# A graph network with expert layers on one core: the last expert layer over gathered blocks, counts reduced in parts, and old sums scaled on ScalarE

## The chip, the cores and the metric

The kernel runs on one core of a Trainium2 chip. The metric is the device time of one execution in microseconds (us). One program holds the whole network; all its intermediate values stay in on-chip memory or in scratch tensors in device memory.

## What is computed

`x` has 3125 rows of 256. Four times a graph layer and a feed-forward layer are added to it, each on the normalised `x`. Three of these eight layers matter here.

```python
# L0 graph layer: attention over 53125 edges, grouped by destination
m = segment_max(score, col); ex = exp(score - m[col])
agg = segment_sum(ex / segment_sum(ex, col)[col] * msg[edge], col)
# L2 graph layer
alpha = tanh(sum(h[row] * h[col], axis=1))
out = segment_sum(h[col] * alpha, row) / clip(segment_sum(1, row), 1)
x = x + 0.1 * h + 0.9 * out
# L3 feed-forward layer: 8 experts, 2 of them count for each row
top_vals, top_idx = top_k(xn @ Wr + br, 2)      # xn: layernorm * gamma + beta
w = softmax(top_vals)                           # spread over 8 columns, zero elsewhere
for e in range(8):
    h = gelu(xn @ W1[e] + b1[e])                # 256 -> 512
    y = y + (h @ W2[e] + b2[e]) * w[:, e]       # 512 -> 256
```

## The kernel before

Rows are cut into T = 25 tiles of 128 (the last is padded). `R.x`, the normalised `R.xn` and its transpose `R.xt` stay in on-chip memory. Each step of a layer is a `Stage` with its own semaphores and a barrier of all engines at its end, so that stages follow one another and a gain in one stage is not hidden by another. Within a stage each engine has its own program, and semaphores order them. A float32 matmul shows as two MATMUL and two LDWEIGHTS records; a float32 transpose shows as one of each.

**The last experts** (`experts`, called by `l3_ffn`). For each tile and each of the 8 experts TensorE makes the hidden values (L573: 8 matmuls of 128 columns, 16 records), ScalarE applies Gelu (L622), TensorE multiplies by the second matrix (L588: 4 matmuls of 256 columns, 8 records), and VectorE adds the result, scaled by the gate, to `R.x` (L651). All 200 pairs are computed, also the 150 whose gate is zero. SyncE loads all weights in front (L545 to L549), and nobody starts before they are there. The output is stored by the next stage (L150).

**The L2 graph layer** (`similarity_gnn`). For each destination tile, the products with all 25 tiles are made in 7 groups of `JG`, six of 4 tiles and one of 1 tile: TensorE makes dot products (L1779), ScalarE takes tanh (L1813), VectorE multiplies by the edge counts `cnt` (L1834), TensorE sums weighted rows into `po` (L726). After the last group VectorE adds the counts of all 25 tiles in one reduction over 3200 elements per partition (L1839); TensorE turns that into a column of `po` with a matmul with ones (L1793), and only then signals `out_ready`. TensorE itself waits for `out_ready` before it frees `cnt` and starts the next tile; VectorE divides and adds (L1844 to L1850). SyncE loads the counts of the tile after next when a slot is freed (L1761).

**The first edge loop** (`hgt_edges`, L0 graph layer). 512 edges sorted by destination form a block; there are 128 blocks, driven by `each_block` in groups of 8 unrolled blocks. A running maximum per destination is kept, so that the sums of a destination tile have to be scaled when the maximum rises. For block i, TensorE masks scores (L2857, two halves), spreads queries (L2794), spreads maxima (L2818), makes one-hot matrices (L2807, L2810) and adds up (`add_up`, L2828, for block i-1); VectorE takes the maxima (L2961), multiplies (L2939), reduces (L2946), and merges block i-1: it multiplies the old sums of the tile by the correction (L2979), waits for TensorE's sums, adds the degree column (L2983), and adds the sums (L2984). ScalarE makes the one-hot matrices (L2893, L2896), two exponentials, and scales the gathered rows (L2887). POOL gathers the rows of a block (L2776, four DMAs). TensorE and VectorE read the tile numbers of the next group into registers at the head of each group; ScalarE reads none. The last graph layer has a like loop, `gat_edges`, in which ScalarE already scales the old sums (L1531).

## Time and profile before

| | us |
|---|---|
| median of 2 runs | 9955.17 (9925.31 to 9985.02) |
| the profiled execution | 9953.71 |
| its span, first to last instruction | 9951.7 |

The profile comes from that one execution. Its first part gives the busy time of each engine, the second cuts the span into 40 equal slices. A timeline row gives the start, the duration (of a run of like instructions, their common extent), engine, line, operands and count, and in brackets how long the engine had been idle and what released it. A row of the waits gives the total, how often, and the longest. A windows row gives the length of a stretch, then busy time and count for TensorE matmuls, weight loads, VectorE, ScalarE and POOL, the granted TensorE clock as a share of full speed, the share of the DMA engines and their GB/s.

### The profile page before, as it was taken

How to read it: one execution, taken by the hardware profiler on the slowest of the kernel's cores; microseconds unless marked ns; L12 is line 12 of the kernel's file. 1: busy time of each engine (PE TensorE's matmuls, PEld its weight loads, DVE VectorE, ACT ScalarE, POOL GpSimd, SP SyncE). 2: the span in 40 equal slices, each digit the busy share in tenths (PEclk: the TensorE clock that was granted, in tenths of full speed). 3: DMA queues.
4: the chain of work that ended last, by engine and by line, in shares of the span. 5: the costliest groups of instructions: out<-in, count | busy, mean ns of one | idle time of the engine just before them, and what ended most of it. 6: DMA issues, size and time to landing. Idle time of an engine off the chain costs nothing. (4 is left out here: it accounts for less than half of the span.)

```text
span 9951.7 us, 152971 instructions
## 1 busy us (share of the span) xinstructions
PE 8089.8 (81%) x39091; PEld 5788.6 (58%) x39092; DVE 5304.1 (53%) x13642; ACT 4303.5 (43%) x13895; POOL 3760.6 (38%) x3839
## 2 busy tenths in 40 slices
PE   4886888874566497778888979799979989995999
PEld 2333444444555375357776658666656656663998
DVE  4426777756777501213444651377757767775111
ACT  0025666631111022111115653487767867773333
POOL 3764333304666372000005530266545636651000
PEclk9997777787877698769885559877777877775999
DMA  1044444441111031002111120133433333332000
GB/s 34 13 187 139 108 111 109 111 185 19 0 0 0 11 119 57 0 17 53 53 46 13 12 24 0 42 93 90 87 82 87 94 67 99 91 88 52 0 0 13
DMA packets 464761, 598.86 MB, mean 60 GB/s; under 512 B 250003, under 2 KB 369174, under 8 KB 454680
## 3 DMA queue, kind: packets, MB, share of 16 engines
q0 software_dynamic: 207360, 355.64, 16.9%
q1 hardware_dynamic: 257176, 240.85, 7.5%
q14 instruction: 161, 1.32, 0.0%
q8 instruction: 64, 1.05, 0.0%
HBM read 478.91 MB, written 117.31 MB: 60 GB/s over the span
## 5 line engine op out<-in xcount | busy, mean ns | idle before, releaser
L1436 POOL DMA_INDIRECT l3g_e_rows<-l3g_rows,l3g_e_records x1536 | 1487.6, 968 | 930.7 <-PE l3g_e_sums L1506 472.5
L1506 PE MATMUL l3g_e_sums<-l3g_e_rows,l3g_e_one_hot 128*128 128x260 f32 x3072 | 1157.2, 542 | 3.4 <-ACT l3g_e_rows L1554 2.5
L1583 DVE TENSOR_REDUCE l3g_e_block_max<-l3g_e_masked 128x2 f32<-128x1024 f32 x768 | 903.2, 1217 | 122.7 <-PE l3g_e_masked L1495 111.6
L1506 PEld LDWEIGHTS l3g_e_sums<-l3g_e_rows,l3g_e_one_hot 128*128 128x128 f32 x3072 | 777.2, 264 | 209.9 <-issue 21.5
L449 POOL DMA_INDIRECT edge_counts<-l0f_experts_total,l0f_experts_idx x416 | 642.4, 1544 | 411.0 <-issue 253.1
L1554 ACT ACTIVATE l3g_e_rows<-l3g_e_rows 128x64 f32<-128x64 f32 x3072 | 775.4, 335 | 12.5
L2776 POOL DMA_INDIRECT l0g_edges_rows<-hgt_rows,l0g_edges_records x512 | 485.2, 948 | 734.5 <-PE l0g_edges_sums L2828 605.2
L1454 PEld LDWEIGHTS l3g_e_spread<-l3g_dst_max,l3g_e_one_hot_turned 128*128 128x128 f32 x3072 | 424.9, 214 | 228.8 <-issue 228.4
L2887 ACT ACTIVATE l0g_edges_rows<-l0g_edges_rows 128x64 f32<-128x64 f32 x2048 | 514.4, 334 | 4.2
L1454 PE MATMUL l3g_e_spread<-l3g_dst_max,l3g_e_one_hot_turned 128*128 x3072 | 459.0, 276 | 41.1 <-ACT l3g_e_one_hot_turned L1559 22.6
L622 ACT ACTIVATE l0f_experts_hT<-l0f_experts_ph,l0f_experts_b 128x128 f32<-128x128 f32 x400 | 125.3, 364 | 815.2 <-PE l0f_experts_ph L573 815.2
L902 POOL DMA_INDIRECT edge_records<-se_records,se_positions x416 | 403.9, 971 | 167.5 <-issue 126.2
L460 PE MATMUL l0f_experts_pk<-ident,l0f_experts_key_wide 128*128 128x128 f32 x420 | 94.4, 365 | 456.8 <-DVE l0f_experts_key_wide L477 456.8
L1495 PE MATMUL l3g_e_masked<-l3g_e_codes_turned,row_codes 32*128 32x512 bf16 x1536 | 453.1, 419 | 0.0
L1531 ACT ACTIVATE xn_all<-xn_all,l3g_e_correction x1536 | 405.5, 337 | 71.1 <-issue 64.5
L1436 POOL DMA_INDIRECT l2f_e_rows<-l2f_rows,l2f_e_records x352 | 332.2, 944 | 268.9 <-PE l2f_e_sums L1506 165.4
L573 PE MATMUL l3f_experts_ph<-xt_all,l3f_experts_w 128*128 (+1 forms) x3200 | 394.9, 277 | 45.9 <-ACTq L616 45.9
L573 PEld LDWEIGHTS l3f_experts_ph<-xt_all,l3f_experts_w 128*128 128x128 f32 x3200 | 387.5, 193 | 64.8 <-ACTq L616 46.0
L622 ACT ACTIVATE l3f_experts_hT<-l3f_experts_ph,l3f_experts_b 128x128 f32<-128x128 f32 x800 | 228.7, 369 | 450.3 <-PE l3f_experts_ph L573 450.3
L651 DVE SCALAR_TENSOR_TENSOR x_all<-l3f_experts_py,gates,x_all 128x256 f32 x200 | 96.7, 484 | 608.9 <-PE l3f_experts_py L588 608.9
L488 DVE SCALAR_TENSOR_TENSOR l0f_experts_same<-l0f_experts_pk,l0f_experts_key,l0f_experts_earlier 128x512 f32<-128x512 f32 x416 | 310.4, 746 | 185.9 <-POOLq L454 185.9
L1834 DVE TENSOR_TENSOR l2g_weights<-l2g_tanh,l2g_cnt 128x512 f32<-128x512 f32 (+1 forms) x175 | 111.1, 635 | 526.6 <-ACT l2g_tanh L1813 424.6
(746 smaller groups left out, 17768.1 us busy)
## 6 DMA issues: line engine op xcount, KB each, us to landing
hgt_rows<-l0g_r_rows SPq DMA_DIRECT2D x25, 2064.0 KB
edge_counts<-l0g_ap_zeros SPq DMA_DIRECT2D x25, 1600.0 KB
l1g_cnt<-edge_counts SPq DMA_DIRECT2D x25, 1600.0 KB
l2g_cnt<-edge_counts SPq DMA_DIRECT2D x25, 1600.0 KB
l3g_e_rows<-l3g_rows,l3g_e_records POOLq DMA_INDIRECT x1536
l3g_rows<-xn_all SPq DMA_DIRECT2D x15, 650.0 KB
l3g_e_records<-edge_records SPq DMA_DIRECT2D x384, 24.0 KB
l0g_edges_rows<-hgt_rows,l0g_edges_records POOLq DMA_INDIRECT x512
```

What stands on the lines that cost most here:

```text
L449: self.nc.gpsimd.indirect_dma_start(out=self.table[:, :], in_=self.total[:, b, a:a + 1], in_offset=None, compute_op=ALU.add, out_offset=ba ...
L573: ins = nc.tensor.matmul(ph[:, e % 2, h * P:(h + 1) * P], w1s[:, e, c, h * P:(h + 1) * P], R.xt[:, c, ds(i * P, P)], start=(c == 0), stop= ...
L902: self.nc.gpsimd.indirect_dma_start(out=self.rec[:, :], in_=self.recs[:, c, :], in_offset=None, out_offset=bass.IndirectOffsetOnAxis(ap=se ...
L1436: nc.gpsimd.indirect_dma_start(out=Gt[:, k, a, 0:ROW_W], out_offset=None, in_=S.table[:, :], in_offset=bass.IndirectOffsetOnAxis(ap=recs[: ...
L1454: ins = nc.tensor.matmul(pd[:, a * 8:(a + 1) * 8], hotT[:, k % ROWS4, a * P:(a + 1) * P], S.dn[:, ds(t, 1), :].rearrange("p a c -> p (a c) ...
L1495: ins = nc.tensor.matmul(pu[:, h, :], R.codes[:, h, :], zt[:, k % 2, :], start=True, stop=True)
L1506: ins = nc.tensor.matmul(po[:, 0:HF1], hot[:, k % ROWS4, a], Gt[:, k, a, 0:HF1], start=(a == 0), stop=(a == CHUNKS - 1))
L1531: ins = nc.scalar.activation(a[:, h], a[:, h], ACT.Copy, scale=corr[:, k % ROWS4, h:h + 1])
L1554: ins = nc.scalar.activation(r, r, ACT.Copy, scale=Gt[:, k, a, h * (F + 1) + F:(h + 1) * (F + 1)])
L1583: nc.vector.tensor_reduce(tm[:, k % 2, 2 * half:2 * half + 2], pu[:, 2 * half:2 * half + 2, :], AX_X, ALU.max).then_inc(max_read, 1)
L2776: nc.gpsimd.indirect_dma_start(out=Gt[:, k, a, 0:HGT_W], out_offset=None, in_=S.table[:, :], in_offset=bass.IndirectOffsetOnAxis(ap=recs[: ...
L2887: ins = nc.scalar.activation(r, r, ACT.Copy, scale=rows_of(k)[:, a, h, F:F + 1])
```

## The change

1. **Last experts over gathered blocks.** `sparse_experts` takes the place of `experts` in `l3_ffn`. Rows go to a scratch tensor. VectorE works out for each of the two choices of a row its place in a list sorted by expert, where each expert's part is padded to 128. 50 pairs of one-hot matrices (`hot_low`, `hot_high`) and matmuls turn the places into a list of row numbers and gates. Then 56 blocks of 128 places (`expert_blocks`: (2 x 3125 + 8 x 127) // 128) are computed: POOL gathers the rows of a block, 4 buffers ahead; TensorE transposes them (`turn`, 2 transposes), multiplies by the first matrix of the block's expert (`layer1`, 2 matmuls of 512 columns), transposes the hidden values (`turn_hidden`, 4), multiplies by the second (`layer2`, 4 matmuls of 256 columns). ScalarE copies both transposes back and applies Gelu (512 elements); VectorE adds the bias, and adds and scales the result, which SyncE stores. The number of the expert is read into registers of TensorE and VectorE every 8 blocks. When all results are stored, POOL gathers the two results of each row, 50 gathers over 8 buffers, and VectorE adds them to `R.x`. Both bias tensors are loaded spread over 128 partitions (16 KB and 8 KB each). All of this is straight-line code, without a loop.
2. **Counts in parts.** In `similarity_gnn` VectorE reduces the counts of 8 tiles after groups 1, 3 and 5; TensorE adds the three parts and the last tile's counts with four matmuls with ones.
3. **Degree column with the sums.** In `hgt_edges` the degree is column 261 of the sums, added by the one addition; it is copied out once at the end (`hgt_finish`), and one clearing of it goes.
4. **ScalarE scales the old sums** in `hgt_edges`: four ACTIVATE of 65 columns at the head of ScalarE's step (`rescale`), instead of one multiplication on VectorE. ScalarE now reads tile numbers too.

The diff, cut:

```diff
@@ -675,6 +675,343 @@
+    HC = H // P
+    NB = expert_blocks(E)
+    GR = 4
+    GA = 8
+    rows = nc.dram_tensor(name + "_rows", [NP, D], F32).ap()
+    results = nc.dram_tensor(name + "_results", [(NB + 1) * P, D], F32).ap()
...
+                sp.dma_start(rows.rearrange("(t p) d -> p t d", p=P), R.xn[:]).then_inc(stored, 16)
+                for e in range(E):
+                    sp.dma_start(w1s[:, e], w1[e].rearrange("(c p) h -> p c h", p=P)).then_inc(loaded, 16)
+                    sp.dma_start(w2s[:, e], w2[e].rearrange("(c p) d -> p c d", p=P)).then_inc(loaded, 16)
...
+                sp.wait_ge(const, 3)
+                sp.dma_start(results[NB * P:(NB + 1) * P, :], none[:]).then_inc(none_stored, 16)
+                for b in range(NB):
+                    sp.wait_ge(scaled, b + 1)
+                    sp.dma_start(results[b * P:(b + 1) * P, :], yo[:, b % 4]).then_inc(y_stored[b % 4], 16)
...
+                pool.wait_ge(listed_all, 1)
+                for b in range(NB):
+                    if b >= GR:
+                        pool.wait_ge(turned, b - GR + 1)
+                    nc.gpsimd.indirect_dma_start(
+                        out=gx[:, b % GR], out_offset=None, in_=rows[:, :],
+                        in_offset=bass.IndirectOffsetOnAxis(ap=order[:, b:b + 1], axis=0)).then_inc(x_gathered[b % GR], 16)
+                for k in range(4):
+                    pool.wait_ge(y_stored[k], 16 * ((NB - 1 - k) // 4 + 1))
+                pool.wait_ge(none_stored, 16)
+                for j in range(2 * T):
+                    t, s = back(j)
+                    if j >= GA:
+                        pool.wait_ge(added, j - GA + 1)
+                    nc.gpsimd.indirect_dma_start(
+                        out=ga[:, j % GA], out_offset=None, in_=results[:, :],
+                        in_offset=bass.IndirectOffsetOnAxis(ap=at_i[:, s, t:t + 1], axis=0)).then_inc(returned[j % GA], 16)
...
+                    pe.wait_ge(hot_made, j + 1)
+                    nc.tensor.matmul(pl[:, 0:2 * NB], hot_low[:, j % 4], hot_high[:, j % 4].rearrange("p a b -> p (a b)"),
+                                     start=(j == 0), stop=(j == 2 * T - 1)).then_inc(listed, 1)
+                pe.wait_ge(loaded, 16 * (2 * E + 2))
...
+                    e = experts_of(pe, chosen, b)
+                    pe.wait_ge(x_kept, b + 1)
+                    if b >= 2:
+                        pe.wait_ge(biased, b - 1)
+                    for c in range(NC):
+                        ins = nc.tensor.matmul(ph[:, b % 2, 0:H], xT[:, b % 2, c],
+                                               w1s[:, e, c, :].rearrange("p a h -> p (a h)"),
+                                               start=(c == 0), stop=(c == NC - 1))
+                    ins.then_inc(hidden, 1)
...
+                for s in range(NB + 3):
+                    if s < NB:
+                        turn(s)
+                    if 0 <= s - 1 < NB:
+                        layer1(s - 1)
+                    if 0 <= s - 3 < NB:
+                        layer2(s - 3)
+                    if 0 <= s - 2 < NB:
+                        turn_hidden(s - 2)
...
+                for s in range(NB + 2):
+                    if s < NB:
+                        keep(s)
+                    if 0 <= s - 2:
+                        keep_hidden(s - 2)
+                    if 0 <= s - 1 < NB:
+                        activate(s - 1)
...
+                for j in range(2 * T):
+                    t, s = back(j)
+                    if j >= 4:
+                        dve.wait_ge(listed, j - 3)
+                    nc.vector.tensor_scalar(hot_low[:, j % 4], lane[:], low[:, s, t:t + 1], None, ALU.is_equal)
+                    nc.vector.tensor_scalar(hot_high[:, j % 4, 0], lane[:, 0:NB], high[:, s, t:t + 1], token[:, t:t + 1],
+                                            ALU.is_equal, ALU.mult)
+                    nc.vector.tensor_scalar(hot_high[:, j % 4, 1], lane[:, 0:NB], high[:, s, t:t + 1],
+                                            got[:, s, 1, t:t + 1], ALU.is_equal, ALU.mult).then_inc(hot_made, 1)
...
+                for j in range(2 * T):
+                    t, s = back(j)
+                    dve.wait_ge(returned[j % GA], 16 * (j // GA + 1))
+                    if s:
+                        dve.wait_ge(added, j)
+                    nc.vector.tensor_tensor(R.x[:, t], R.x[:, t], ga[:, j % GA], ALU.add).then_inc(added, 1)
@@ -704,7 +1041,7 @@
-    experts(nc, R, "l3f_experts", 8, 2 * D, A["L3_ffn_W1"], A["L3_ffn_b1"], A["L3_ffn_W2"], A["L3_ffn_b2"], False)
+    sparse_experts(nc, R, "l3f_experts", 8, 2 * D, A["L3_ffn_W1"], A["L3_ffn_b1"], A["L3_ffn_W2"], A["L3_ffn_b2"])
...
@@ -1736,7 +2073,7 @@
-        counted = st.sb("counted", [P, 2, P])
+        counted = st.sb("counted", [P, 2, 3, P])
...
@@ -1789,8 +2126,10 @@
-                    pe.wait_ge(count_ready, jt + 1)
-                    nc.tensor.matmul(po[:, b, D:D + 1], counted[:, b], R.ones[:, 0:1], start=True, stop=True
+                    pe.wait_ge(count_ready, jt * 3 + 3)
+                    for n in range(3):
+                        nc.tensor.matmul(po[:, b, D:D + 1], counted[:, b, n], R.ones[:, 0:1], start=(n == 0), stop=False)
+                    nc.tensor.matmul(po[:, b, D:D + 1], cnt[:, b, T - 1], R.ones[:, 0:1], start=False, stop=True
                                      ).then_inc(out_ready, 1)
                     pe.wait_ge(out_ready, jt + 1)
...
@@ -1836,8 +2175,10 @@
                         dve.wait_ge(weighed, n + 1)
                         dve.sem_inc(th_free, 1)
-                    nc.vector.tensor_reduce(counted[:, b], cnt[:, b].rearrange("p t n -> p n t"), AX_X, ALU.add
-                                            ).then_inc(count_ready, 1)
+                        if q % 2:
+                            nc.vector.tensor_reduce(counted[:, b, q // 2],
+                                                    cnt[:, b, JG[q - 1][0]:hi].rearrange("p t n -> p n t"), AX_X, ALU.add
+                                                    ).then_inc(count_ready, 1)
...
@@ -2887,7 +3228,17 @@
+                def rescale(i, k, t):
+                    a = S.acc[:, ds(t, 1)].rearrange("p a h f -> p (a h) f")
+                    act.wait_ge(corrected, i + 1)
+                    act.wait_ge(merged, i + 1)
+                    for h in range(HEADS):
+                        ins = nc.scalar.activation(a[:, h], a[:, h], ACT.Copy, scale=corr[:, k % RING, h:h + 1])
+                    ins.then_inc(rescaled, 1)
+
                 def one(i, k, q, at, tile):
+                    if live(at, -1):
+                        rescale(i - 1, (k - 1) % RING, tile(-1))
...
@@ -2914,7 +3265,7 @@
-                each_block(nc, act, S, 5, None, one)
+                each_block(nc, act, S, 5, 0, one)
...
@@ -2973,16 +3324,10 @@
                 def merge(i, k, t):
-                    a = S.acc[:, ds(t, 1)].rearrange("p a h f -> p (a h) f")
-                    dve.wait_ge(corrected, i + 1)
-                    dve.wait_ge(merged, i + 1)
-                    ch.link(nc.vector.tensor_tensor(a, a, corr[:, k % RING].unsqueeze(2).to_broadcast([P, HEADS, F + 1]),
-                                                    ALU.mult))
+                    dve.wait_ge(rescaled, i + 1)
                     dve.wait_ge(summed, i + 1 + RING)
-                    n = R.deg[:, ds(t, 1)]
-                    nc.vector.tensor_tensor(n, n, po[:, HF1:HF1 + 1], ALU.add)
-                    nc.vector.tensor_tensor(a, a, po[:, 0:HF1].rearrange("p (h f) -> p h f", h=HEADS), ALU.add
-                                            ).then_inc(merged, 1)
+                    s = S.sums[:, ds(t, 1)].rearrange("p a w -> p (a w)")
+                    nc.vector.tensor_tensor(s, s, po[:, 0:HF1 + 1], ALU.add).then_inc(merged, 1)
```

## Rows read from the trace of the kernel before

**Rows 1.** The profile's page: the granted TensorE clock in 40 slices, in tenths.
```profile
PEclk9997777787877698769885559877777877775999
```

**Rows 2.** Windows: first edge loop, L2 graph layer, loads and loop of the last experts.
```profile
839.00:2080.00 1241.00, 1004.78 (x5135) 610.69 (x5133) 922.12 (x2266) 812.74 (x2782) 459.58 (x485) 0.74 0.40 107
4471.00:5215.00 744.00, 622.24 (x3768) 578.72 (x3768) 290.21 (x324) 95.37 (x173) 0.00 (x0) 0.90 0.20 53
...
9180.00:9206.00 26.00, 0.00 (x0) 0.00 (x0) 0.00 (x0) 0.00 (x0) 0.00 (x0) 0.50 1.01 315
...
9206.00:9937.00 731.00, 728.97 (x4875) 669.79 (x4875) 116.19 (x275) 260.82 (x825) 0.00 (x0) 1.00 0.00 0
...
9937.00:9951.70 14.70, 0.00 (x0) 0.00 (x0) 0.00 (x0) 0.00 (x0) 0.00 (x0) 0.59 0.65 218
```

**Rows 3.** Timeline of the last experts: first load, one period, last addition.
```profile
9177.91 0.39 SPq L545 DMA_DIRECT2D l3f_experts_w<-in_L_ffn_W_dram  x1
...
9604.62 1.60 PEld L588 LDWEIGHTS l3f_experts_py<-l3f_experts_w,l3f_experts_hT 128*128 128x128 f32 x8
...
9606.24 1.97 PEld L573 LDWEIGHTS l3f_experts_ph<-xt_all,l3f_experts_w 128*128 128x128 f32 x16
...
9608.13 1.60 PEld L588 LDWEIGHTS l3f_experts_py<-l3f_experts_w,l3f_experts_hT 128*128 128x128 f32 x8
...
9935.54 0.42 DVE L664 TENSOR_TENSOR x_all<-x_all,l3f_experts_pb 128x256 f32 x1
```

**Rows 4.** Timeline of VectorE in the gates of the last experts.
```profile
9164.26 0.37 DVE L358 TENSOR_TENSOR l3f_gates_greater<-l3f_gates_values 128x200 f32<-128x200 f32 x1
9164.55 0.36 DVE L359 TENSOR_TENSOR l3f_gates_equal<-l3f_gates_values 128x200 f32<-128x200 f32 x1
```

**Rows 5.** Timeline of the first edge loop's start: gathers back to back, first use.
```profile
809.21 0.95 POOL L2776 DMA_INDIRECT l0g_edges_rows<-hgt_rows,l0g_edges_records  x1 [0.30 <-issue]
...
810.46 0.95 POOL L2776 DMA_INDIRECT l0g_edges_rows<-hgt_rows,l0g_edges_records  x1 [0.30 <-issue]
...
812.99 1.29 DVE L2939 TENSOR_TENSOR l0g_edges_rows<-l0g_edges_queries,l0g_edges_rows 128x512 f32<-128x512 f32 x2 [7.23 <-DMA l0g_edges_rows<-hgt_rows,l0g_edges_records]
```

**Rows 6.** Timeline of the last layernorm: ten float32 transposes.
```profile
9105.88 1.99 PEld L235 LDWEIGHTS l3f_ln_pt<-ident,xn_all 128*128 128x128 f32 x10 [65.19 <-DVE xn_all L223]
```

**Rows 7.** Timeline of the L2 graph layer: the end of one tile, the next one's start.
```profile
4817.28 0.60 ACT L1813 ACTIVATE l2g_tanh<-l2g_ps 128x512 f32<-128x512 f32 x1 [2.92 <-PE l2g_ps L1779]
4817.91 0.69 DVE L1834 TENSOR_TENSOR l2g_weights<-l2g_tanh,l2g_cnt 128x512 f32<-128x512 f32 x1 [2.82 <-ACT l2g_tanh L1813]
...
4819.25 2.32 PE L726 MATMUL l2g_po<-xn_all,l2g_weights 128*128 128x256 f32 x10
...
4820.20 5.53 DVE L1839 TENSOR_REDUCE l2g_counted<-l2g_cnt 128x128 f32<-128x3200 f32 x1
...
4825.78 0.38 PE L1793 MATMUL l2g_po<-ones,l2g_counted 128*128 128x1 f32 x2 [4.20 <-DVE l2g_counted L1839]
...
4826.56 5.22 PEld L1779 LDWEIGHTS l2g_ps<-xt_all 128*128 128x128 f32 x32 [0.48 <-issue]
```

**Rows 8.** Waits of the first edge loop, 839 to 2080 us.
```profile
ACT l0g_edges_one_hot_turned L2893 <- PE l0g_edges_turns L2810: 317.1, 124, 5.8
...
DVE deg L2983 <- PE l0g_edges_sums L2828: 50.6, 51, 3.8
...
PE l0g_edges_queries L2794 <- issue: 36.5, 15, 2.6
...
DVE deg L2983 <- DVE xn_all L2979: 14.5, 68, 0.2
```

**Rows 9.** Timeline of the first edge loop: one merge on VectorE.
```profile
1204.66 0.44 DVE L2979 TENSOR_TENSOR xn_all<-xn_all,l0g_edges_correction 128x260 f32 x1
...
1205.38 0.42 DVE L2984 TENSOR_TENSOR xn_all<-xn_all,l0g_edges_sums 128x260 f32 x1
```

**Rows 10.** Groups of the page: ScalarE's scaling of old sums in the last graph layer.
```profile
L1531 ACT ACTIVATE xn_all<-xn_all,l3g_e_correction x1536 | 405.5, 337 | 71.1 <-issue 64.5
```

251 lines of the change are left out of this document (246 added, 5 removed).

## The prediction

> **What bounds the kernel now.** I read the page first, then windows by stage, then the timeline and the waits inside the three stages that the change touches. The stages are separated by barriers, so each stage's own length is what counts, and the busy shares of the whole span say little. The slices show that the granted clock moves between its two levels, 1.2 and 2.4 GHz, all along the span, and is at the upper one at the end [rows 1]. The windows [rows 2] give three different pictures.
>
> The last experts are bound by TensorE without a gap: 729 of 731 us busy, clock 1.00. One period of tile and expert is 9608.13 - 9604.62 = 3.51 us [rows 3], and 200 of them make 702 us. From the first load (9177.9) to the last addition (9936.0) it is 758 us. The L2 graph layer takes 744 us for 25 tiles, 29.8 us each, with TensorE busy 84% and the clock at 0.90. At the end of each tile TensorE finishes its sums and then stands 4.2 us until VectorE's reduction of 5.53 us is through [rows 7]. The first edge loop takes 1241 us for 128 blocks, 9.7 us each; no engine is full (TensorE 81%, VectorE 74%, ScalarE 65%), the clock is 0.74, and the work goes round a ring of waits in which sometimes VectorE and sometimes TensorE is late.
>
> **Part 1, the last experts.** The old loop does 200 x 12 matmuls; the new one does 56 x 6 wider ones and 56 x 6 transposes. The new stage has four stretches in series.
>
> *Head, 55 us.* SyncE moves 3.3 MB of rows out, then 8.4 MB of weights and 3.1 MB of spread biases in. TensorE waits for all of them. At 218 GB/s for the rows (the rate of the final store, which has the same shape) and 315 GB/s for the loads [rows 2] this is 15 + 37 = 52 us, and 2 for landing, 54. Beside it VectorE builds the list: about 62 small operations and 50 x 3 for the one-hot matrices. Operations of 200 columns start every 0.29 us [rows 4]. The small ones at that: 18 us; the 150, narrower, between nothing and 0.29 each, so 0 to 43; I take 0.19, near the row, 28. List and first gather (3.8 us, below) come to 50 us. The two run side by side, so 55; ends 46 and 70.
>
> *Blocks, 279 us.* The old period moves 16 x 128 + 8 x 256 = 4096 columns in 3.51 us. A block's two layers move 4 x 512 + 8 x 256, again 4096 columns with fewer weight loads: 3.5 us. Six transposes are 768 columns: 0.66 us at that rate; ten of them took 1.99 us where the clock was low [rows 6], so six would be 1.2. With 0.3 for the hand-offs (an estimate from the small gaps in the old loop, which it is nearest to) a block is 4.5 us, ends 4.2 and 5.0. 56 x 4.5 = 252. The order hides the rest: ScalarE has two copies and a Gelu per block, each at most 0.60 us long, VectorE a bias addition of 0.69 us and two shorter operations (both by the 512-column rows of rows 7), so both are under 2 us of 4.5. What they produce is asked for a step later. The gathers run 4 ahead and POOL can start one every 1.25 us [rows 5], so they hide too; if that cover went, each block would show 3.8 us. Not hidden are TensorE's register reads: reading a group of tile numbers cost 36.5 / 15 = 2.4 us in the edge loop [rows 8]; here 7 times, 17 us. After a pause the clock is low for a while: 32 dot products took 5.22 us where two groups at the upper level take 2 x 1.89 = 3.78 [rows 3, 7], 1.4 us, 7 times, 10 us.
>
> *Drain, 5 us*: last second layer, scaling, store (estimate; the gather's landing is the nearest row).
>
> *Return, 66 us.* Only when the last result is stored does POOL start 50 gathers, at 810.46 - 809.21 = 1.25 us each. A gather that started at 809.21 was used at 812.99, 3.8 us later [rows 5]. 49 x 1.25 + 3.8 + 0.4 = 65.5. Eight buffers are 10 us deep, more than 3.8, so VectorE's additions hide. Rows are half as long as in that trace, so it is hardly more; below, transfers without POOL's issue cost would give perhaps 40.
>
> Sum 55 + 279 + 5 + 66 = 405 against 758: **353 us less**; ends 258 and 413.
>
> **Part 2, counts in parts.** A part covers 1024 elements instead of 3200: 5.53 x 1024 / 3200 = 1.8 us. VectorE stands 2.8 us before each 512-column product [rows 7], so the parts after groups 1 and 3 hide. The one after group 5 ends at about 18.60 + 1.8 = 20.4; the last small product then ends at 20.7 instead of 20.1, still within TensorE's sums of group 5, whose ten records run from 19.25 to 21.57. So the pause of 4.2 us goes. What is late next is TensorE itself: four count matmuls instead of one, six more records of 0.12 (one dot product, 1.97 / 16) to 0.2 us, 0.8 us, and then the wait for `out_ready`, as before 0.78 us from count to next dot product. That short pause stays. If it is short enough for the clock to stay up, another 1.4 us per tile comes back. 4.2 + 1.4 - 0.8 = 4.8 us, times 25: **120 us less**. If the clock still falls, 4.2 - 1.2 = 3.0, 75 us. Upper end: a clock of 0.90 over 29.8 us is 3 us of lost speed, 4.2 + 3.0 - 0.7 = 6.5, 160 us.
>
> **Parts 3 and 4, the first edge loop.** On VectorE the multiplication, its link and the degree addition go: 1205.38 - 1204.66 = 0.72 us per block [rows 9]. Whether that shortens the block depends on what VectorE finds next, TensorE's sums. Of the merges listed, 68 waited only for VectorE's own multiplication, 51 waited for the sums, 1.0 us on average [rows 8]. The 68 gain 0.72, the 51 only the small addition, 0.1. Scaled to 128 blocks: 73 x 0.72 + 55 x 0.1 = 58 us. A faster VectorE makes TensorE late more often; I take **45 us less**. Upper end 128 x 0.72 = 92. The price is on ScalarE: four operations at 405.5 / 1536 = 0.26 us [rows 10], 1.06 us per block, and a register read per group. Behind them is queued the making of the one-hot matrices, for which ScalarE now stands 317.1 / 124 = 2.6 us waiting for TensorE [rows 8]. The scaling fits in that. At a group's head 2.4 + 1.06 exceeds it by 0.9; 16 times, -15 us as lower end. The merge of the block before, for which the scaling waits, is done by then.
>
> **Sum.** 353 + 120 + 45 = 518. The profiled execution took 9953.7 us, 2.0 more than its span, and the median of the runs is 9955.2, so the two stand for each other: 9953.7 - 518 = **9,436 us**.
>
> **Rivals.**
> 1. *The clock stays down in the new expert stage.* For: it had 1.00 only in a loop without any gap, while the edge loop with its many hand-offs has 0.74 [rows 2]. Against: here TensorE is the only late engine, and at the lower level it would be fuller still. Price: at 1.2 GHz the 4.2 us of work become 8.4, a block 8.7, 56 x 8.7 + 17 = 504, the stage 630, the total 9953.7 - 128 - 165 = 9,661; with the clock at 0.75, 5.9 a block, 9,504. The Trainium skill has a rule that speaks for this rival: "TensorE: Matmul & The Clock Gate", Part 4: PE-mode transpose, says that transposes do not count as TensorE activity for the faster clock in the way matmuls do, and six of a block's twelve operations are transposes. No row here shows transposes alone at length; the clock was 0.50 in the stretch of the ten, but TensorE was mostly idle there.
> 2. *Only the expert stage gives.* The L2 clock still falls at each tile, and the edge loop is held by TensorE's sums: 353 + 75 + 0, 9,526. For: the 0.78 us pause remains, and 51 merges already wait for sums.
> 3. *The blocks run one after another, slower than before.* If each block's chain were not overlapped (gather 3.8, transposes, copy, layer at the lower clock, bias, Gelu, transposes, copy, layer, scaling, result), with about 3.5 us for each layer at 1.2 GHz, 1.2 for transposes, 3.7 for ScalarE's and VectorE's six operations and 1.8 for nine hand-offs of 0.2, it is 17.5 us: 56 x 17.5 + 55 + 71 = 1106, 348 more, less 165: 10,137. It decides from (758 + 165 - 126) / 56 = 14.2 us per block. Against: all buffers are double or fourfold, and the order places each wait a step behind its producer.
>
> **How the numbers follow.** The forecast as said 0.70, rival 1 0.12, rival 2 0.15, rival 3 0.03. The range is 9,350 to 9,570: below by part 1's better end (60 less) and some of the clock in part 2; above by rival 2 and the half-way case of rival 1; the rest of rivals 1 and 3 and the far low ends are left out. A change of 2% is about what a measurement of this kernel can tell from none; 9,755 is that bound, and only rival 3 and mishaps not foreseen lie above it: faster 0.95, same 0.02, slower 0.03.
>
> **What would show it.** In the profile after: first block transpose some 55 us after the first load; 4.5 us per block at clock near 1.00; seven pauses of TensorE of 2.4 us; 50 gathers at 1.25 us. In the L2 layer 25 us per tile and no wait of TensorE on a reduction. In the edge loop no L2979 partner on VectorE, most merges waiting for sums, 9.35 us per block. It is wrong if blocks take over 6 us, if the head is set by the list (over 60 us), or if the edge loop does not get shorter.

## The result, and the profile after

The changed kernel takes 9306.8 us (2 runs, 9290.9 to 9322.7) against 9955.2: ratio 0.935, 95% interval 0.921 to 0.949. A later set of five runs of the same code beside nine of the kernel before gave 0.9338 (0.9317 to 0.9359). The forecast of 9,436 us had the sign, and most of the size, but the time lies 129 us under it, and 43 us under the lower end of its range, 9,350. The profiled execution took 9322.7 us, span 9321.0, so 630.7 us of span are gone.

The windows after, for the three stages, columns as in [rows 2]: first edge loop, L2 graph layer, then head, blocks and return of the last experts.

```profile
839.00:1998.00 1159.00, 956.93 (x5140) 592.83 (x5138) 855.26 (x2010) 929.53 (x3293) 459.20 (x486) 0.77 0.44 114
4419.00:4987.00 568.00, 553.45 (x3795) 517.47 (x3794) 283.07 (x361) 92.65 (x168) 0.00 (x0) 1.00 0.26 66
8943.00:8995.80 52.80, 33.50 (x104) 26.12 (x104) 47.29 (x223) 0.00 (x0) 2.41 (x4) 0.50 0.82 286
8995.80:9230.60 234.80, 232.74 (x1008) 162.42 (x1008) 81.53 (x166) 79.44 (x169) 50.62 (x54) 0.99 0.21 62
9234.00:9299.10 65.10, 0.00 (x0) 0.00 (x0) 21.27 (x50) 0.00 (x0) 47.27 (x50) 0.50 0.35 101
```

Against [rows 2], the clock of the L2 layer is 1.00 where it was 0.90, the blocks have 0.99, and that of the edge loop rose a little. Stage by stage, from first to last instruction of the same kind in both profiles:

| stretch | before | after | less | forecast |
|---|---|---|---|---|
| last experts | 758 | 357 | 401 | 353 |
| L2 graph layer | 761 | 610 | 151 | 120 |
| first edge loop | 1249 | 1167 | 81 | 45 |
| all others | | | -3 | 0 |

The first line ends with the last addition. The store of the output behind it takes 22 us after and 16 before, so the two experts stages differ by 395 us up to the end of the span; those 6 us are in the last line.

The timeline of the last experts after, which answers to [rows 3, 5]:

```profile
8991.78 0.21 DVE L981 COPY l3f_experts_gate<-3f_experts_hidden_turned 128x56 f32<-128x56 f32 x1
...
8992.83 1.01 POOL L801 DMA_INDIRECT l3f_experts_gathered<-l3f_experts_rows,l3f_experts_order  x1 [49.78 <-DVEq L982]
...
8995.85 0.66 PE L833 MATMUL l3f_experts_turned<-ident,l3f_experts_gathered 128*128 128x128 f32 x2 [4.99 <-DMA l3f_experts_gathered<-l3f_experts_rows,l3f_experts_order]
...
9101.32 0.60 PE L853 MATMUL 3f_experts_hidden_turned<-ident,l3f_experts_hidden 128*128 128x128 f32 x4
9101.75 0.38 PE L833 MATMUL l3f_experts_turned<-ident,l3f_experts_gathered 128*128 128x128 f32 x2
9101.97 1.88 PE L843 MATMUL l3f_experts_hidden_sums<-l3f_experts_w,l3f_experts_xT 128*128 x4
9103.69 1.89 PE L862 MATMUL l3f_experts_y<-l3f_experts_w,l3f_experts_hT 128*128 x8
9105.42 0.60 PE L853 MATMUL 3f_experts_hidden_turned<-ident,l3f_experts_hidden 128*128 128x128 f32 x4
...
9234.16 0.94 POOL L811 DMA_INDIRECT l3f_experts_returned<-l3f_experts_results,l3f_experts_at_i  x1 [32.38 <-DMA l3f_experts_results<-l3f_experts_result]
...
9298.61 0.42 DVE L1012 TENSOR_TENSOR x_all<-x_all,l3f_experts_returned 128x256 f32<-128x256 f32 x1 [0.57 <-DMA l3f_experts_returned<-l3f_experts_results,l3f_experts_at_i]
```

The first gather starts right behind the list's last operation (L981; its releaser is VectorE's queue at L982), and the first transpose behind the gather: the list sets the head, not the loads. The windows of 8944 to 8984 us and of 8985 to 8992 us show that the transfers were through 8 us before the gather:

```profile
8944.00:8984.00 40.00, 25.93 (x82) 20.16 (x82) 38.64 (x183) 0.00 (x0) 0.00 (x0) 0.50 1.05 365
8985.00:8992.00 7.00, 5.86 (x19) 4.49 (x18) 6.85 (x30) 0.00 (x0) 0.00 (x0) 0.50 0.00 1
```

A block's period is 9105.42 - 9101.32 = 4.10 us, and no row in it has a wait. The return takes 9299.0 - 9234.2 = 65 us.

The timeline of the L2 layer after, at a tile's end, beside [rows 7]:

```profile
4675.81 1.92 DVE L2179 TENSOR_REDUCE l2g_counted<-l2g_cnt 128x128 f32<-128x1024 f32 x1
...
4676.31 2.37 PE L1063 MATMUL l2g_po<-xn_all,l2g_weights 128*128 128x256 f32 x10
...
4678.52 0.72 PE L2131 MATMUL l2g_po<-ones,l2g_counted 128*128 128x1 f32 x6
...
4679.11 0.36 PE L2132 MATMUL l2g_po<-ones,l2g_cnt 128*128 128x1 f32 x2
...
4679.88 3.83 PE L2116 MATMUL l2g_ps<-xt_all 128*128 x32 [0.41 <-PE l2g_po L2132]
```

The last part of the counts ends at 4677.73, inside TensorE's sums. The pause of 4.20 us is gone. The short pause behind the counts stays: from tile to tile it is by turns 0.4 and 0.8 us, before as after. The 32 dot products take 3.83 us in each of the 24 tiles after the first (5.44 in the first). Before, they took 5.27 to 6.76 us, 6.1 on average.

The waits of the first edge loop after, 839 to 1998 us (total, times, longest), beside [rows 8]; the last row is TensorE's wait of the row above it in the kernel before, 839 to 2080 us:

```profile
ACT l0g_edges_one_hot_turned L3244 <- PE l0g_edges_turns L3151: 137.5, 71, 4.2
...
DVE xn_all L3330 <- PE l0g_edges_sums L3169: 89.4, 60, 3.2
...
PE l0g_edges_queries L3135 <- issue: 37.5, 15, 2.6
...
PE l0g_edges_masked L3198 <- DVE l0g_edges_block_max L3312: 110.1, 125, 1.3
```
```profile
PE l0g_edges_masked L2857 <- DVE l0g_edges_block_max L2961: 153.2, 125, 1.8
```

ScalarE's scaling went where the forecast put it: into its wait for TensorE, which fell from 317 to 138 us. VectorE waits for the sums in 60 merges, 1.5 us each, where it had waited in 51, 1.0 each. TensorE waits for VectorE's block maximum in nearly every block, 0.9 us where it was 1.2: 43 us less in all.

### The profile page after: what moved, and what is told of

It is laid out like the page before. It is cut to its first block and busy times, and to the rows that moved or that the text cites. A ratio compares the mean times of both kernels' runs of the same rounds, so it can differ in the third digit from the quotient of the medians.

```text
span 9321.0 us, 145102 instructions
## 1 busy us (share of the span) xinstructions
PE 7528.1 (81%) x35478; PEld 5249.4 (56%) x35479; DVE 5272.0 (57%) x13603; ACT 4237.1 (45%) x13751; POOL 3861.3 (41%) x3948
## 5 line engine op out<-in xcount | busy, mean ns | idle before, releaser
L3169 PE MATMUL l0g_edges_sums<-l0g_edges_rows,l0g_edges_one_hot 128*128 128x261 f32 x1024 | 365.8, 517 | 1.4 <-ACT l0g_edges_rows L3228 1.3
L460 PEld LDWEIGHTS l0f_experts_pk<-ident,l0f_experts_key_wide 128*128 128x128 f32 x420 | 59.9, 179 | 501.4 <-DVE l0f_experts_key_wide L477 501.3
L1876 ACT ACTIVATE l3g_e_codes_turned<-l3g_e_turns 32x512 bf16<-32x512 bf16 x384 | 223.5, 582 | 260.1 <-PE l3g_e_turns L1804 259.4
L1896 ACT ACTIVATE l3g_e_one_hot_turned<-l3g_e_turns,ones 128x512 f32<-128x512 f32 x384 | 260.7, 679 | 168.2 <-PE l3g_e_turns L1824 167.1
L3312 DVE TENSOR_REDUCE l0g_edges_block_max<-l0g_edges_masked 128x2 f32<-128x1024 f32 x256 | 312.3, 1220 | 20.3 <-PE l0g_edges_masked L3198 14.2
```

Source lines behind the costliest of these rows:

```text
L3169: ins = nc.tensor.matmul(po[:, 0:HF1 + 1], hot[:, k % RING, a], Gt[:, k, a, D:ONE + 1], start=(a == 0), stop=(a == CHUNKS - 1))
```

## The experiments

Each run stands beside the kernel before on the same chip. "Loop" is the time from the first to the last block maximum of the first edge loop in the profile.

**One part undone at a time.** Part 1: the old dense experts are called again.

```diff
-    sparse_experts(nc, R, "l3f_experts", 8, 2 * D, ...)
+    experts(nc, R, "l3f_experts", 8, 2 * D, ..., False)
```

> The kernel after, with the last expert layer computed as before (all 200 pairs of tile and expert); counts in parts and both edits of the edge loop stay. The trace after gave 356.7 us for this stage against 758.0. Theory: the stages are in series and independent, so the whole time rises by 401 us, to about 9,708. Rival: part of the 401 us was only shifted in from elsewhere (the stages ahead end differently, the clock at the start of the stage differs), then the rise is clearly smaller, near the 353 us of the prediction.

0.9714 (0.9684 to 0.9744). From the last operation of the gates to the end of the span it is 774 us, against 381 in a profile of the kernel after: 393 us are this part's, as the theory had it. The ratios give 0.9714 - 0.9338 of 9975 us = 375, and their intervals, some 37 us either way, include it.

Part 2: one reduction over 25 tiles, one count product.

> The kernel after, with the counts of the L2 graph layer reduced in one operation after the last group again. Theory: the stage goes back to 29.8 us per tile from 23.7, 151 us more, clock 0.90 again. Rival, as the prediction had it: 4.8 us per tile, 120 us.

0.9478 (0.9459 to 0.9498). The tile is back at 29.79 us, the clock at 0.90, the stage at 759 us: 149 to 151 us are this part's, as the theory had it.

Part 4: VectorE scales the old sums, the degree column stays in the sums.

```diff
-                    dve.wait_ge(rescaled, i + 1)
+                    a = S.acc[:, ds(t, 1)].rearrange("p a h f -> p (a h) f")
+                    dve.wait_ge(corrected, i + 1)
+                    dve.wait_ge(merged, i + 1)
+                    ch.link(nc.vector.tensor_tensor(a, a, corr[:, k % RING]..., ALU.mult))
```

> The kernel after, with the scaling of the old sums in the first edge loop back on VectorE; the degree column stays in the sums. Theory A: VectorE's chain sets the length of nearly every block, also of those whose merge showed a wait for TensorE's sums, so the loop gets about 0.55 us per block longer, 70 us. Theory B, the prediction's count: only the 57% of merges without such a wait count, 0.57 x 0.65 x 128 = 47 us or less. Rival C: the loop gained by the clock (0.74 before, 0.77 after), and TensorE's own rows are what got shorter; then the clock falls back to 0.74 here and the waits for the sums stay as they are after.

> The kernel after with VectorE scaling the old sums (part 4 alone undone), run a second time, since the loop's time differs by up to 35 us between executions of the same code. Theory V: 1185 to 1215 us in the loop again, some 45 us over the mean of the kernel after. Rival W (the first time was one of the scatter): 1140 to 1175 us.

0.9414 (0.9383 to 0.9446), loop 1199 us; the second time 0.9402 (0.9374 to 0.943), loop 1216 us. Against the mean of the kernel after (1152, below) that is 47 and 64 us more, so the first result was not scatter; the two do not decide between the 70 and the 47 us of the first expectation. TensorE's wait for the block maximum is back at its old length; the second time, 839 to 2030 us:

```profile
PE l0g_edges_masked L3198 <- DVE l0g_edges_block_max L3302: 148.6, 125, 1.6
```

The clock, 0.77 and 0.76, did not fall to the 0.74 of before.

Part 3: the degree column added by an instruction of its own; first still beside the sums, then in its own tile.

```diff
-                    nc.vector.tensor_tensor(s, s, po[:, 0:HF1 + 1], ALU.add).then_inc(merged, 1)
+                    nc.vector.tensor_tensor(s[:, HF1:HF1 + 1], s[:, HF1:HF1 + 1], po[:, HF1:HF1 + 1], ALU.add)
+                    nc.vector.tensor_tensor(s[:, 0:HF1], s[:, 0:HF1], po[:, 0:HF1], ALU.add).then_inc(merged, 1)
```

> The kernel after, with the degree column added by a VectorE operation of its own ahead of the sums. Theory A: it stands behind the wait for the sums, so all blocks pay it, at 0.07 us between starts before: 9 us. Theory B: nothing that can be measured, under 3 us in the stage.

> The kernel after with the degree in a tile of its own again (part 3 undone wholly), ScalarE scaling. Nothing of the result changes. The loop of the kernel after has taken 1138 to 1173 us in eight profiles. Theory V (with ScalarE scaling, VectorE waits for the sums in most merges, and the small addition goes into that wait): 1138 to 1175 us. Rival W (the separate address, with its register instruction in each block, is what costs): 1185 to 1215 us.

0.9353 (0.9324 to 0.9381), loop 1147 us; in its own tile 0.937 (0.9343 to 0.9396), loop 1176 us. Neither stands clear of the kernel after. Both parts undone but for the place of the column:

> The kernel after with VectorE scaling the old sums and with the degree column added by an instruction of its own: VectorE then does in each block of the first edge loop what it does in the kernel before, only the degree lies beside the sums; 40 one-column fills ahead of the loop keep its code clear of the reloading at each turn. Theory V (VectorE's chain sets the block there, and each instruction on it counts): the loop takes about as long as in the kernel before without its pauses, 1225 to 1245 us. Rival W (a second addition costs nothing, as it did with ScalarE scaling; what the kernel before loses more is elsewhere): as with one addition, 1185 to 1210 us.

0.9442 (0.9417 to 0.9466), loop 1246 us, that of the kernel before (1249). So the extra addition costs 1246 - 1208 = 38 us of loop while VectorE scales (1208 is the mean of the two runs above), and TensorE's own records grow by about as much, from 956 and 979 to 1011 us. While ScalarE scales it costs 0 to 24 us, within the scatter.

**The unchanged kernel after, again.**

> The kernel after, unchanged, as the base for the experiments on the same chip and for a closer ratio: 0.933 to 0.937 of the kernel before. Both theories expect the same.

0.9338, loop 1138 us. With it the loop's code has nine profiles (this one, the first, and those of experiments elsewhere): 1138 to 1173 us, mean 1152. So the 81 us of the table are 97 on average, with one profile of the kernel before, and differences under some 25 us between single profiles of this loop say nothing.

**Is it the pauses at the group heads?** Before, VectorE stands at the head of 13 of the groups of eight blocks, 2.9 to 4.0 us each and 43 in all, and after it does not. The queue of instruction transfers differs too. From the timeline and the transfer queues of the kernel before, 820 to 1980 us (packets, MB, share):

```profile
1221.64 1.23 DVE L2961 TENSOR_REDUCE l0g_edges_block_max<-l0g_edges_masked 128x2 f32<-128x1024 f32 x1 [3.35 <-issue]
```
```profile
q14 instruction: 73, 0.60, 0.2%
```

After, the same queue carries 11 packets. The test moves the code of the kernel before by 40 instructions and leaves the loop alone:

```diff
+                for n in range(40):
+                    nc.vector.memset(spare[:, n:n + 1], 0.0)
                 ch.link(nc.vector.memset(S.acc[:], 0.0))
```

> The kernel before, unchanged but for 40 one-column fills on VectorE ahead of the first edge loop (about 3 us), which move the loop's code 40 instructions on. In the kernel before, VectorE pauses 3.35 us at the head of each of the 14 groups of eight blocks, and the queue of instruction transfers carries 73 packets in the loop, against 11 in the kernel after. Theory P (the loop's code is fetched anew at each turn, because of where it lies against the blocks in which code is fetched): some 10 packets instead of 73, no pauses, the loop 1249 - 14 x 3.2 = 1204 us, the whole 40 to 45 us shorter than the kernel before. Rival Q (the pause belongs to the longer body, or to the separate address of the degree tile): everything as before, 1249 us and 73 packets.

The queue in this run, and VectorE's waits in the loop, 818 to 2068 us, first before, then in this run:

```profile
q14 instruction: 8, 0.07, 0.0%
```
```profile
DVE l0g_edges_exponents L2956 <- PE l0g_edges_spread L2818: 68.1, 68, 3.5
DVE l0g_edges_block_max L2961 <- issue: 45.3, 27, 4.0
```
```profile
DVE l0g_edges_exponents L2959 <- PE l0g_edges_spread L2821: 104.5, 83, 3.2
...
DVE l0g_edges_block_max L2964 <- issue: 4.6, 14, 0.4
```

The pauses are gone (none over 0.4 us), the packets too, and yet the loop is 1242 us, 7 less. The whole is 0.9969 (0.9949 to 0.999), 10 to 51 us less. So where the loop lies causes both the packets and the pauses, which is read here as code being fetched again at each turn. They mostly fell into time in which others were late anyway: of the 41 us less at the block maximum, 36 come back as a longer wait for TensorE's spread maxima, some 3 us at each group's head. They do not explain the gap; how the rest of those 10 to 51 us comes about stays open. That the code is fetched in blocks and that a taken branch out of the two held at hand has to wait is what the Trainium skill says ("Runtime: NRT & Kernel Launch", Instruction fetch mechanics); the packets agree, in that there are many while the pauses last and few without them.

> The kernel after with five one-column fills on VectorE in each block of the first edge loop, 40 more instructions in the loop's body (about as many as in the kernel before, or a few more). Theory P (code fetched anew where the body lies over one block of code more): the pause of about 3.3 us at each of 14 group heads and some 60 instruction packets come back, 46 us, and the fills themselves add 0.1 to 0.3 us a block where VectorE is waited for, 12 to 38 us: the loop takes 1167 + 58 to 84 = 1225 to 1250 us. Rival Q (the pause came from the degree tile's own address): no pauses, some 10 packets, the loop 1180 to 1205 us.

0.9324 (0.9283 to 0.9364), loop 1141 us, 14 packets: neither the pause nor a cost. The longer body lies elsewhere in the code too (20 more VectorE instructions stand ahead of its first block maximum, 40 in the shifted kernel), so this run doesn't speak against the fetching; its expectation had overlooked that. Neither of its theories had the loop as short as 1141 us.

**More work on VectorE, on ScalarE.** One product over 260 columns more in each merge, four operations of 65 columns more before each scaling.

> The kernel after with one more VectorE product over 260 columns (0.43 us) in each merge of the first edge loop, between the wait for ScalarE's scaling and the wait for the sums; nothing of the result changes. The loop's base is 1152 us, the mean of eight profiles of the same code (1138 to 1173). Theory V (VectorE waits for the sums in half of the merges, so about half of the added work lies in those waits): 1152 + 0.5 x 125 x 0.43 = 1180 us, 1165 to 1200. Rival W (VectorE's chain still sets every block): 1152 + 54 = 1206 us or more. Rival X (VectorE has slack everywhere): 1138 to 1165 us.

> The kernel after with four more ScalarE instructions of 65 columns (about 0.26 us each) in front of the scaling of the old sums in each block of the first edge loop, 1.06 us a block of ScalarE's time; nothing of the result changes. Theory V (ScalarE is now the busiest engine of the loop, 922 of 1148 us in the profile after, and has at most 1.8 us a block to spare): 1152 us plus a part of 125 x 1.06 = 132 us, 1190 to 1260 us. Rival X (ScalarE's slack takes it all): 1138 to 1175 us.

0.9352 (0.9319 to 0.9385), loop 1150 us; 0.9359 (0.9316 to 0.9402), loop 1161 us. Neither shows in the loop's length. The first result is odd at first sight: 0.43 us more on VectorE costs nothing, though taking away as much had given 55 (1208 to 1152). It does cost waits, though: TensorE's for the block maximum, 839 to 1978 us in that run, lies between the 110 us of after and the 149 of VectorE scaling:

```profile
PE l0g_edges_masked L3199 <- DVE l0g_edges_block_max L3314: 133.5, 125, 1.4
```

Windows over the loop, from first to last block maximum, show what differs. In this order: the kernel before, VectorE scaling (second time), after, after again, one more product on VectorE.

```profile
818.60:2067.50 1248.90, 1011.82 (x5188) 613.75 (x5188) 931.99 (x2282) 816.71 (x2785) 475.01 (x502) 0.74 0.41 109
```
```profile
818.40:2034.60 1216.20, 979.18 (x5189) 598.09 (x5188) 920.97 (x2156) 816.06 (x2786) 479.81 (x502) 0.76 0.43 112
```
```profile
819.70:1987.20 1167.50, 964.55 (x5188) 595.99 (x5187) 865.94 (x2030) 932.53 (x3291) 473.62 (x502) 0.76 0.45 117
```
```profile
817.60:1955.40 1137.80, 925.32 (x5188) 578.08 (x5188) 862.60 (x2029) 930.95 (x3291) 473.78 (x502) 0.80 0.46 120
```
```profile
817.40:1967.00 1149.60, 914.43 (x5188) 572.10 (x5187) 902.62 (x2156) 933.09 (x3291) 477.30 (x502) 0.81 0.46 118
```

The same 5188 records of TensorE take 1012 us before and 925 to 973 in the nine profiles of the loop after, at a granted clock of 0.74 and 0.76 to 0.80. With one more product on VectorE they take 914, less than in any of the nine, and that hid its cost. In the scatter of identical code, too, the long loops are those with the low clock. They lie on one line: loop = 1152 + 0.74 x (TensorE's busy time - 945), and none of the nine is more than 1 us off it. An estimate by this line takes the clock out of a comparison:

| loop | TensorE busy | by the line | measured | over the line |
|---|---|---|---|---|
| before | 1012 | 1202 | 1249 | 47 |
| VectorE scaling | 956, 979 | 1161, 1178 | 1199, 1216 | 38, 38 |
| both on VectorE | 1011 | 1201 | 1246 | 45 |
| one more product on VectorE | 914 | 1130 | 1150 | 20 |
| four more on ScalarE | 950 | 1156 | 1161 | 5 |

So VectorE still sets part of the block, and ScalarE hardly any. Beyond 925 to 973 us the line is extended, which makes its first and third row rougher. The line suggests that the clock carries a good part of this stage, which the last run tests. It puts four products of the identity with itself where TensorE stands about 1 us for VectorE's block maximum:

```diff
                    if half == 0:
                        pe.wait_ge(scores_kept, i + 2)
+                        pe.wait_ge(multiplied, i + 2)
+                        for m in range(4):
+                            nc.tensor.matmul(pq[:, 0, 0:P], R.ident[:], R.ident[:], start=True, stop=True)
```

> The kernel after with four extra 128-column float32 products on TensorE in each block of the first edge loop (identity by identity, written where the next queries overwrite them), in the place where TensorE waits about 1 us for VectorE's block maximum; nothing of the result changes. Nine profiles of the same loop code took 1138 to 1173 us, and their TensorE busy time for the same 5188 products goes with it: 925 us at a granted clock of 0.80, 973 us at 0.76. Theory C (the clock carries most of what the loop gained and most of its scatter, and work in the pause keeps it up): the clock rises above 0.81, the products of the kernel itself take less, and the loop is 1100 to 1135 us, the whole 15 to 50 us shorter than the kernel after. Rival D (the clock does not answer to so little, and the products only fill a wait): clock 0.76 to 0.80, loop 1140 to 1175 us. Rival E (they do not fit the wait): up to 128 x 0.5 = 64 us more.

Its window over the loop, and the groups of its own and the added products:

```profile
822.40:1861.00 1038.60, 877.48 (x6204) 601.41 (x6202) 859.87 (x2029) 929.20 (x3288) 472.79 (x500) 0.99 0.51 131
```
```profile
L3169 PE MATMUL l0g_edges_sums<-l0g_edges_rows,l0g_edges_one_hot 128*128 128x261 f32 x1008 | 256.7, 398 | 0.0
...
L3197 PE MATMUL l0g_edges_queries<-ident 128*128 128x128 f32 x1016 | 148.8, 290 | 57.3 <-ACT l0g_edges_scores_turned L3262 57.3
```

The clock is 0.99, the kernel's own products take 877 - 149 = 729 us in place of 925 to 973, and the loop is 1039 us, 113 less than the mean. The whole is 0.9254 (0.9234 to 0.9274), 9232.7 us: faster than both kernels, by 0.0084 of 9990 = 84 us than the kernel after, more so than the theory had expected.

**The L2 layer: pause and clock.** One more reduction on VectorE at each tile's end, over 8 or over 16 tiles of counts, which the count products wait for.

```diff
+                    nc.vector.tensor_reduce(spare[:], cnt[:, b, 0:8].rearrange("p t n -> p n t"), AX_X, ALU.add
+                                            ).then_inc(count_ready, 1)
```

> The kernel after with one more reduction on VectorE at the end of each tile of the L2 graph layer (over eight tiles of the counts, about 1.9 us), which TensorE's count products wait for; nothing of the result changes. TensorE's pause at the tile's end grows from 0.5 to about 2.2 us. Theory A (what the change gives in this layer is the reduction that is no longer waited for, plus the clock that stays at full rate): if a pause of 2.2 us leaves the clock at 1.00, the tile takes 23.66 + 1.7 = 25.3 us and the layer's clock stays at 0.99, 41 us more in all. Theory B (each pause costs clock, also a short one): 26.5 us or more and a clock of 0.93 or less.

> As the experiment with the short pause, with the reduction over sixteen tiles (about 3.5 us), so that TensorE's pause at the tile's end is about that of the kernel before (3.9 us). Theory A (one long pause in a tile drops the clock to its lower level for some columns after it): the clock of the layer falls to about 0.90 to 0.92 and the tile takes 23.66 + 3.3 + 1.5 to 2.3 = 28.5 to 29.3 us. Theory B (the clock in the kernel before was low for another reason than this pause): clock 0.99 and 27.0 us a tile.

Timelines, first the short pause (a tile that stays at the full clock, one that doesn't), then the long one:

```profile
4461.46 3.83 PE L2117 MATMUL l2g_ps<-xt_all 128*128 x32 [0.41 <-PE l2g_po L2133]
...
4486.89 5.46 PE L2117 MATMUL l2g_ps<-xt_all 128*128 x32 [0.79 <-PE l2g_po L2133]
```
```profile
4679.15 0.83 PE L2132 MATMUL l2g_po<-ones,l2g_counted 128*128 128x1 f32 x6 [3.04 <-DVE l2g_spare L2183]
...
4680.99 5.22 PE L2117 MATMUL l2g_ps<-xt_all 128*128 x32 [0.79 <-PE l2g_po L2133]
```

Long: 29.23 us a tile and clock 0.91, theory A. Short: 26.46 us, clock 0.95, between the theories, 0.9391 (0.9359 to 0.9424) in all. Of the 24 tiles after the first, 18 have 5.46 us and 6 have 3.83, with the same pause of 1.3 us ahead of the counts. What differs is the pause behind the counts: all 11 tiles with 0.8 us there dropped, and of the 13 with 0.4 or 0.5 us only 7. So a pause of 1.3 us can cost the clock or not, and which it does goes partly with the second pause; 0.4 to 0.8 us alone did in none of the 24 tiles after, and one of 3 us did in every one of 24 tiles (5.19 us and more). The whole, 9441.1 us with the long pause, has the ratio 0.9468 (0.9437 to 0.95).

**The expert blocks: transposes and register reads.** Each transpose three times; the register read for every block in place of every eighth.

> The kernel after with each of the six transposes of an expert block done three times (same result). Theory A (TensorE is the bound of the blocks, and transposes leave its clock alone): a block takes 4.10 + 12 x 0.137 = 5.7 us at a granted clock of 1.00, 56 x 1.6 = 92 us more. Rival B (transposes do not count as work that keeps the clock up, rival 1 of the prediction with three times the cause): the granted clock of the blocks falls under 0.9, and a block takes 6.5 us or more, 135 us or more in all.

> The kernel after with the expert's number read from memory into a register for every block on TensorE and on VectorE, 56 times instead of 7 times for eight blocks each. Theory A (the read runs ahead of the work, in the queue of the engine, and costs the blocks nothing, as the even period of 4.10 us in the profile suggests): 0 to 15 us more. Rival B (each read stops TensorE, 2.4 us as the prediction counted for each of the seven): 49 x 2.4 = 118 us more, or, if a read of one number is shorter than that of eight, 49 x 0.4 = 20 us and more.

Windows over the blocks, the first of the tripled transposes, and the reads of the second run on both queues:

```profile
8983.20:9290.00 306.80, 305.26 (x1678) 236.38 (x1679) 81.49 (x166) 79.43 (x169) 50.67 (x54) 0.99 0.16 48
```
```profile
L767 DVEq TENSOR_LOAD <-l3f_experts_expert x56: 299/304/327, 8997.7 to 9226.9; - x56
L767 PEldq TENSOR_LOAD <-l3f_experts_expert x56: 299/374/402, 9002.5 to 9224.0; - x56
```

With 18 transposes in a period of 5.41 us (4.10 + 12 x 0.109) the clock is still 0.99: 9381 - 9309 = 72 us more of span than in the repeated profile of the kernel after, 0.9419 (0.9395 to 0.9442). That is theory A with a cheaper transpose than the 0.137 us it had counted. The 56 reads take 0.30 to 0.40 us each in the queue, and the blocks take 221.1 us from the first to the last transpose of gathered rows where they took 220.8: nothing, 0.9342 (0.9319 to 0.9365) in all.

**The list.** One of its one-hots on GpSimd.

> The kernel after with one of the three one-hots of each list step (the 128 columns of the row number, 50 of them) made on GpSimd, which is idle there, in place of VectorE. Theory A (the list is made at VectorE's pace, and the first gather waits for the list, not for the loads): the list of 50 steps shortens by about 0.2 us a step, the head of the expert stage from 53 to about 43 us, the whole 10 us less. Rival B (the loads of the weights end last, or GpSimd is slower at it than VectorE's step): no change, or 10 to 60 us more in the head.

0.9368 (0.9346 to 0.939), no gain. GpSimd's operation takes 0.606 us against VectorE's 0.29, and paces the list at 0.58 us a step, where it was 0.63: 3 us in the head's profile.

## Why the prediction was right, and where it failed

*What bounds the kernel.* Right for the experts and the L2 layer. For the edge loop "no engine is full" was right, but the clock of 0.74 stood there as a fact and entered no term. That is the step that failed: the clock's part in the edge loop was put at nothing and is worth some 50 us, an estimate made below, and in the L2 layer it was taken at 1.4 us a tile for 2.3. Beside it, part 1 was charged 49 us for hand-offs, register reads and a clock dip that did not show.

*Part 1, 353 forecast, 393 to 401 measured.* Head 53 (forecast 55), but for another reason, so its closeness is partly luck: the list of 50 us and the first gather set it, and the loads, forecast at 54 us and 315 GB/s, ran at 365 GB/s and ended 8 us earlier. The step from list to gather was in the text at 50. Drain 3.6 (5) and return 65 (66) as said. The blocks took 235 for 279, and three terms of that were mis-sized: the block is 4.10, not 4.5, since it is the layers and transposes (3.45 and 0.65) and no hand-off cost at all (22 us less); the seven register reads, taken at 2.4 us from the edge loop, hide in the queue (17); and with no pause there is no clock dip (10). Against these 49 stand 5 us in which the first blocks fill the order and the last ones leave it (235 - 56 x 4.10), which had no term. The nearest row for the reads had been a stop of TensorE at a loop's head, not a read inside straight code. Rival 1 did not happen. The rule of the Trainium skill that spoke for it ("TensorE: Matmul & The Clock Gate", Part 4: PE-mode transpose) is not borne out for transposes among other products: with 6 or 18 of them a block the granted clock is 0.99. No run here has transposes alone. Rival 2 did not happen either: the L2 clock stayed up and the edge loop gained. Rival 3 was far off, at 17.5 us a block.

*Part 2, 120 forecast, 151 measured.* The pause went, as said, and the hiding of the parts was right (1.93 us for 1.8). Mis-sized was the clock: 1.4 us a tile, from one row of weight loads at 5.22. The 32 products had taken up to 6.76 us, 6.1 on average, against 3.83: 2.3 us. The four count products cost 0.4 us more than the one, not 0.8. The short pause behind them is what it was. 4.2 + 2.3 - 0.4 = 6.1; measured 29.80 - 23.65 = 6.1. The experiment with the long pause gives the pause and the clock back.

*Parts 3 and 4, 45 forecast, 81 measured in the first profile, 97 on the average of nine.* Here the mechanism was incomplete. It counted VectorE's 0.72 us against the waits for the sums and left TensorE's products as long as they were. The same products take 1012 - 945 = 67 us less (945 is the mean of the nine profiles). By the line, 0.74 x 67 = 50 us of the 97 are the clock's, for which the forecast had no term, and 47 are left for the shorter work on VectorE, for which it had 45; TensorE's wait for the block maximum alone fell by 43. What was counted was thus sized well, and one whole term was missing. That the clock carries a good part of the loop is shown by the run that fills a pause. Why it rose in the change itself stays open. Shorter pauses of TensorE are not enough as a reason: with VectorE scaling, its wait for the block maximum was as long as before (149 and 155 us for 153), and yet the clock was 0.76 and 0.77, not 0.74; and with that wait at 110 to 114 us it was anything from 0.76 to 0.80. The lower end, ScalarE late at group heads, did not occur: the clock-free part of the gain is no smaller than forecast.

*Sum.* 48 (part 1) + 31 (part 2) + 52 (parts 3 and 4, by the average) are missing, 131 us, all on one side: each time TensorE ran fuller, or at a higher clock, than the rows of before suggested. The range failed with them: its lower end took in 60 us of part 1 and some clock in part 2, and nothing of the edge loop's clock.

## What to carry to other kernels

Where the granted clock of a stage is under 1.00, it belongs in the sum: an edit that shortens TensorE's pauses gives back the pause and the clock behind it, here half as much again in the L2 layer (2.3 us on 4.2). In the edge loop the clock gave about as much as the direct gain (50 and 47 us, an estimate), though there its cause is not shown. Before moving work between other engines, try a few idle products in TensorE's longest short wait; it is the cheapest experiment here and gave, on top of them, about what parts 3 and 4 gave together (84 us of the whole by the ratios, against 104 for undoing both). Repeat the profile of a stage with many hand-offs before reading differences of 2% in it, and compare the engine's waits and its busy time apart: the loop's length alone hid the cost of the added product.

## What the runs showed of the hardware

- Four 128-column float32 products a block took the granted clock of the edge loop from 0.76 to 0.80 up to 0.99, and its TensorE records for the sums from 497 ns each (at 0.80) to 398.
- A pause of 1.3 us, with a second one of 0.4 to 0.8 us close behind, dropped the clock in 18 of 24 tiles and not in 6; 0.4 to 0.8 us alone in none of 24, 3 us in all of 24.
- In nine profiles of the same loop, its length followed TensorE's busy time at 0.74 us per us (925 us and 1138, 973 us and 1173).
- A loop's place in the code alone decided over transfers of instructions and pauses of VectorE while it ran: 73 packets and 13 pauses of 2.9 to 4.0 us, or 8 packets and none. The loop's length hardly changed (1249 and 1242 us).
- A read of one number into a register takes 0.30 to 0.40 us in the queue, of eight 0.60, of the edge loop's tile numbers 2.0 to 2.7; ahead of straight code none of the short ones was seen in the blocks' time.
